# One of ScalarE's two passes in a time convolution moves to GpSimd

## The chip, the cores and the metric

The kernel runs on 1 core of one Trainium2 chip. Its time is device microseconds (us) of one execution. The engines are TensorE (PE; PEld is its weight load), VectorE (DVE), ScalarE (ACT), GpSimd (POOL) and SyncE (SP), which here only issues DMAs.

## The reference

Two layers of the same block act on x of shape (4, 512, 128, 64): batch, time, frequency, hidden. Each time step is a vector of D = 128 x 64 = 8192 values.

```
xn = layernorm(x);  k, v, r = xn@Wk, xn@Wv, sigmoid(xn@Wr)
x += (r * scan(decay, k*v)) @ Wo                      # attention-like part
x += gelu(conv3_over_frequency(layernorm(x)) + freq_b)
to = depthwise_conv3_over_time(layernorm(x)) + time_b # causal, one filter of 3 taps for each of the 8192 channels
x += layernorm(to)
x += gelu(x @ ffn_W1 + b1) @ ffn_W2 + b2
```

With z the centred and scaled x, the time convolution of channel c at time t is `tap2*z[t] + tap1*z[t-1] + tap0*z[t-2] + const`. "The first tap with its constant" is `tap2*z[t] + const`.

## The kernel before, in words

The 4 batches of 512 steps are cut into tiles of 128 steps: 16 tiles a layer, 32 in all. A tile of x lies in SBUF as `xt`, 128 partitions by 64 chunks (`CH`) by 128 steps; partition and chunk together are the 8192 channels, so each chunk has its own per-partition constants. Chunks are worked on in 8 groups of 8 (`NG`, `GC`). Everything is fp32. Each engine runs a program of its own, written in the order of its work, and they meet through semaphores alone.

A tile passes through these stages: attention output added and the frequency convolution (variable `s` over 10 steps), then statistics by a gram matrix on PE (`gram`, L692), then the time convolution, then statistics of its output, then the residual and the feed-forward part. While they run, PE also computes the projections and gram of the next tile (`project`, L702, L703, L692 with `pa`) in portions laid out by hand (`project_next`, with the counts in `D_A` during the time convolution).

Statistics end in the same short chain each time: DVE L441 to L454, the reciprocal root on GpSimd (L280, `rstd`), DVE L456, and a PE broadcast (L710). L280 is all that GpSimd does after its constants; it was written as a hardware loop over layers and one over tiles.

The time convolution of group s has these parts. DVE centres `xt` into `z[:, s % 2]` (L550) and scales it (L557), which increments `z_ready`; group 0 is done in two halves, the first straight from PSUM, with a copy of the rows to SBUF (L569) between them. ACT then makes for each of the 8 chunks two instructions in turn: `to = z*tap2 + const` into SBUF (`affine`, L302, 128x128), and `tap_ps = z*tap1`, shifted by one step, into PSUM (L342, 128x127). It saves the last two columns of z (L344) and increments `z_used`. DVE, one group behind, waits for `z_used`, adds the PSUM part to `to` (L611), adds the two columns from the tile before (L612), and adds the third tap in 8 instructions (L615), which increments `to_done`. PE waits for `to_done` and adds that group's gram into `pg` (L692). The order on DVE is: L550 and L557 of group s, then L611, L612 and L615 of group s-1.

Of the kernel before, what the change touches and what calls it, by code (L numbers as in the profile page):

```python
# [21 lines left out]
ALU = mybir.AluOpType  # L22
# [33 lines left out]
def build(nc, x_in, out, weights):  # L56
# [3 lines left out]
    with ExitStack() as ctx:  # L60
# [6 lines left out]
        def sem(name):  # L67
            return ctx.enter_context(nc.semaphore(name))
# [83 lines left out]
        x2_done = sem("x2_done")  # L152
        gram_done = sem("gram_done")
        to_done = sem("to_done")
        x3_done = sem("x3_done")
        high_done = sem("high_done")
        low_done = sem("low_done")
# [4 lines left out]

        block = ctx.enter_context(nc.Block())
        N_W_LOADS = 13

        def tile_loop(eng, body):

# [94 lines left out]
        @block.gpsimd  # L262
        def _(pool):
            nc.gpsimd.memset(ident[:, :], 0.0).then_inc(consts_set, 1)
            nc.gpsimd.memset(ones[:, :], 1.0).then_inc(consts_set, 1)
            nc.gpsimd.memset(stat[:, 15:16], -0.5).then_inc(consts_set, 1)
            nc.gpsimd.memset(to[:, 0, 0:T], 0.0).then_inc(consts_set, 1)
            nc.gpsimd.memset(to[:, CH + 1, 0:T], 0.0).then_inc(consts_set, 1)
            nc.gpsimd.memset(to[:, :, T:T + 1], 1.0).then_inc(consts_set, 1)
            nc.gpsimd.memset(xt[:, :, T:T + 1], 1.0).then_inc(consts_set, 1)  # L270
            nc.gpsimd.memset(xa[0][:, :, T:T + 1], 1.0).then_inc(consts_set, 1)
            nc.gpsimd.memset(xa[1][:, :, T:T + 1], 1.0).then_inc(consts_set, 1)
            pool.wait_ge(consts_set, 1)
            nc.gpsimd.affine_select(out=ident[:, :], in_=ident[:, :], compare_op=ALU.not_equal, fill=1.0,
                                    base=0, pattern=[[-1, P]], channel_multiplier=1).then_inc(consts_set, 1)
            with pool.Fori(0, LAYERS) as layer:
                def rstd(number):

                    pool.wait_ge(var_ready, number)  # L279
                    nc.gpsimd.tensor_tensor(stat[:, 6:7], stat[:, 5:6], stat[:, 15:16], ALU.pow).then_inc(rstd_ready, 1)  # L280

                for ln in range(2):
                    rstd(layer * LN_PER_LAYER + (ln + 1))
                with pool.Fori(0, TILES) as n:  # L284
                    for ln in range(LN_PER_TILE):
                        rstd(layer * LN_PER_LAYER + n * LN_PER_TILE + (2 + ln + 1))
        N_CONSTS = 10


        @block.scalar  # L290
        def _(act):
            def halves(s):

                return [(0, HC, 1), (HC, GC, 2)] if s == 0 else [(0, GC, s + 2)]

            def affine(dst, it, phase, s, scale, bias, also=None, part=None):

                for i0, i1, count in halves(s) if part is None else [(*part, s + 2)]:
                    act.wait_ge(z_ready, (it * 3 + phase) * ZS + count)
                    for i in range(i0, i1):  # L300
                        c = GC * s + i
                        last = nc.scalar.activation(dst(i), z[:, s % 2, i, :], ACT.Identity,  # L302
                                                    bias=bias[:, c:c + 1], scale=scale[:, c:c + 1])
                        if also is not None:
                            last = also(i)
                    if part is None or i1 == GC:
                        last.then_inc(z_used, 1)

            with act.Fori(0, LAYERS) as layer:

                act.wait_ge(w_loaded, (layer + 1) * (N_W_LOADS * 16))
                nc.scalar.activation(cols[0:STATE, 5:6], cols[0:STATE, 4:5], ACT.Exp).then_inc(prep_act, 1)
                act.wait_ge(prep_act, layer * 2 + 1)
                nc.scalar.activation(cols[0:STATE, 6:7], cols[0:STATE, 5:6], ACT.Exp, scale=-1.0).then_inc(prep_act, 1)

                def gate(ib):

                    act.wait_ge(gate_in, ib + 1)
                    nc.scalar.activation(rr, rr, ACT.Tanh, scale=0.5).then_inc(gate_done, 1)

                gate(layer * (TILES + 1))

                def tile(k, n, b):
                    it = layer * TILES + n

                    for s in range(NG + 2):
                        if s < NG:
                            affine(lambda i: to[:, 1 + GC * s + i, 0:T], it, 0, s, vec[:, G2], vec[:, B2])
                        for j in (2 * s - 3, 2 * s - 2):
                            if 0 <= j < NH:  # L330
                                act.wait_ge(conv_done, it * NH + (j + 1))
                                if j >= 2:
                                    act.wait_ge(x2_done, it * NH + (j - 1))
                                nc.scalar.activation(fo[:, j % 2, :], conv_ps[:, j % 2, :], ACT.Gelu_apprx_tanh,  # L334
                                                     bias=cols[:, 0:1]).then_inc(fo_done, 1)

                    for s in range(NG):

                        if s >= 2:
                            act.wait_ge(to_done, it * NG + (s - 1))  # L340
                        affine(lambda i: to[:, 1 + GC * s + i, 0:T], it, 1, s, tap[:, 2], tap[:, 3],
                               lambda i: nc.scalar.activation(tap_ps[:, s % 2, i, 1:T], z[:, s % 2, i, 0:T - 1],  # L342
                                                              ACT.Identity, scale=tap[:, 1, GC * s + i:GC * s + i + 1]))
                        nc.scalar.activation(ulast[:, GC * s:GC * (s + 1), :], z[:, s % 2, :, T - 2:T],  # L344
                                             ACT.Identity).then_inc(u_saved, 1)

                    def high(j):
                        act.wait_ge(x3_done, it * ZS + (1 if j == 0 else j // 2 + 2))
                        if j >= PARTS:
                            act.wait_ge(up_done, it * NU + 2 * (j - PARTS + 1))  # L350
                        for par in range(2):
                            own = slice(HID * par, HID * (par + 1))
                            nc.scalar.activation(x3_parts[j % PARTS][par][own, :].rearrange("p (c t) -> p c t", t=T),  # L353
                                                 xt[own, HC * j:HC * (j + 1), 0:T], ACT.Identity).then_inc(high_done, 1)

                    for s in range(NG + 2):
                        if s < 2:
                            affine(lambda i: z[:, s % 2, i, :], it, 2, s, vec[:, G4], vec[:, B4])
                        if s == 0:
                            high(0)  # L360
                            high(1)
                        if s >= 2:
                            for u in range(4 * (s - 2), 4 * (s - 1)):
                                act.wait_ge(up_done, it * NU + (u + 1))

                                if u >= 2:
                                    act.wait_ge(down_done, it * NU + (u - 1))
                                nc.scalar.activation(mid[:, u % 2], pf[:, u % 2], ACT.Gelu_apprx_tanh,  # L368
                                                     bias=cols[:, 1 + u % 2:2 + u % 2]).then_inc(mid_done, 1)
                                if u % 2 == 0 and s < NG:  # L370
                                    affine(lambda i: z[:, s % 2, i, :], it, 2, s, vec[:, G4], vec[:, B4],
                                           part=(u // 2 % 2 * HC, (u // 2 % 2 + 1) * HC))
                                if u % 2 == 1 and u // 2 + 2 < NH:
                                    high(u // 2 + 2)
                        if s == 4:
                            gate(layer * (TILES + 1) + n + 1)
                tile_loop(act, tile)
# [3 lines left out]
        def _(dve):  # L381
# [5 lines left out]
            with dve.Fori(0, LAYERS) as layer:  # L387
# [143 lines left out]
                def tile(k, n, b):  # L531
# [11 lines left out]
                    def zs(phase, s):  # L543

                        return (it * 3 + phase) * ZS + (s + 2)
# [50 lines left out]
                    for s in range(NG + 1):  # L596
# [9 lines left out]
                                normalise(x, GC * s, s, rows)  # L606
                        if g >= 0:
                            dve.wait_ge(z_used, zs(1, g))
                            cs = slice(GC * g, GC * (g + 1))
                            tg = to[:, 1 + GC * g:1 + GC * (g + 1), :]  # L610
                            link(v.tensor_tensor(tg[:, :, 1:T], tg[:, :, 1:T], tap_ps[:, g % 2, :, 1:T], ALU.add))  # L611
# [283 lines left out]
```

## Time and profile before

| | |
|---|---|
| median of 3 runs | 7311.83 us (7310.78 to 7314.26) |
| span of the profiled execution, first to last instruction | 7304.0 us |
| busy share of the span: PE, DVE, ACT, POOL | 89%, 72%, 69%, 1% |
| GpSimd instructions | 146 |

Of the profiled execution only the span is recorded. The median lies 7.8 us above it. A row of the timeline gives the start, the duration, the engine, the line, the operation, the tile written and the tiles read, the shape, and in brackets how long the engine was idle before it and what ended that. Engines overlap the end of one instruction with the start of the next, so a row's duration is longer than the step from its start to the next start; where instructions follow each other without a gap, the text counts with the step. A group of equal rows in a row is shown as one with its count.

### The profile page before, as it was taken

To read this page: it belongs to the slowest core of one execution; us is meant where nothing else is said; L and a number is where in the kernel's file an instruction comes from. 1 tells how busy PE (TensorE), PEld (TensorE's weight loads), DVE (VectorE), ACT (ScalarE), POOL (GpSimd) and SP (SyncE) were. 2 spreads that over 40 slices of the span, in tenths; PEclk is the share of its full clock that TensorE was granted. 3 is DMA by queue.
4 is the path that set the end of the run, shared out by engine and by line. 5 is a ranking of instruction groups with operands and counts; after the bars stand their busy time and mean duration, and the time that the engine had idled before them with its cause. 6 is when DMAs were issued, how large, how long until landed. Compare 5 with 4: busy or idle time off the path is not lost.

```text
span 7304.0 us, 106414 instructions
## 1 busy us (share of the span) xinstructions
PE 6495.6 (89%) x35308; PEld 4158.6 (57%) x35308; DVE 5227.8 (72%) x8793; ACT 5076.1 (69%) x11064; POOL 73.8 (1%) x146
## 2 busy tenths in 40 slices
PE   8888989888898888998889889898889898888988
PEld 5556645556555556555565556555566555555555
DVE  3777667777667776767747776767776777767677
ACT  2776677776767776767727776767766777767677
POOL 0000000000000000000000000000000000000000
PEclk9999999999999999999999999999999999999999
DMA  3211122211222212222222212122112222112221
GB/s 120 70 55 48 55 59 64 70 47 47 59 64 64 65 41 58 58 58 70 76 85 64 64 41 58 55 62 70 54 46 58 58 64 70 47 47 58 64 64 35
DMA packets 306909, 440.79 MB, mean 60 GB/s; under 512 B 8352, under 2 KB 271008, under 8 KB 271264
## 3 DMA queue, kind: packets, MB, share of 16 engines
q1 hardware_dynamic: 306336, 433.62, 20.5%
q8 instruction: 302, 4.95, 0.3%
q14 instruction: 271, 2.22, 0.1%
HBM read 299.38 MB, written 134.22 MB: 59 GB/s over the span
## 4 chain that ended last, share of the span: by engine, by line
issue 98%; POOL 1%; PE 1%; DVE 0%; POOLq 0%; ACT 0%; DVEq 0%; ACTq 0%
POOL stat L280 1%; PE py L843 0%; PE pf L827 0%; POOLq L284 0%; DVE z L557 0%; DVE xt L635 0%; ACT z L302 0%; POOLq L279 0%; DVE x_parts L651 0%; PE pf L752 0%; ACT x_parts L353 0%; ACT mid L368 0%; PE pg L710 0%; DVE states L493 0%; PE pg L716 0%
## 5 line engine op out<-in xcount | busy, mean ns | idle before, releaser
L302 ACT ACTIVATE to<-z,vec 128x128 f32<-128x128 f32 x2048 | 816.0, 481 | 863.2 <-DVE z L557 863.2
L843 PE MATMUL py<-mid,w_down 128*64 128x512 f32 x4096 | 1108.3, 618 | 227.1 <-DVE xt L635 158.9
L368 ACT ACTIVATE mid<-pf,cols 128x1024 f32<-128x1024 f32 x1024 | 1134.6, 1108 | 228.9 <-PE pf L827 221.6
L302 ACT ACTIVATE to<-z,tap 128x128 f32<-128x128 f32 x2048 | 986.4, 482 | 346.3 <-DVE z L557 346.3
L302 ACT ACTIVATE z<-z,vec 128x128 f32<-128x128 f32 x2048 | 836.5, 482 | 350.0 <-DVE z L557 344.7
L827 PE MATMUL pf<-x_parts,w_up_lo 128*128 128x512 f32 x2048 | 920.3, 449 | 56.0 <-DVE x_parts L651 56.0
L692 PE MATMUL pg<-to 128*128 128x129 f32 x4096 | 604.1, 308 | 383.5 <-DVE to L615 383.2
L651 DVE TENSOR_TENSOR x_parts<-xt,x_parts 64x512 fp32r<-64x512 f32 x1024 | 702.2, 686 | 248.6 <-ACT x_parts L353 224.9
L702 PE MATMUL pa<-xa,w_proj 128*128 128x128 f32 x4352 | 857.8, 279 | 13.9 <-issue 8.1
L703 PE MATMUL pa<-xa,w_proj 128*128 128x128 f32 x4352 | 853.2, 278 | 0.0
L692 PE MATMUL pa<-xa 128*128 128x129 f32 x4352 | 851.9, 278 | 0.0
L827 PEld LDWEIGHTS pf<-x_parts,w_up_lo 128*128 128x128 f32 x2048 | 384.2, 188 | 798.1 <-issue 621.9
L827 PE MATMUL pf<-x_parts,w_up_hi 128*128 128x512 f32 x2048 | 809.5, 395 | 0.0
L692 PEld LDWEIGHTS pg<-to 128*128 128x128 f32 x4096 | 552.6, 216 | 429.9 <-DVE to L615 292.6
L342 ACT ACTIVATE pf<-z,tap 128x127 f32<-128x127 f32 x2048 | 716.6, 350 | 0.0
L702 PEld LDWEIGHTS pa<-xa,w_proj 128*128 128x128 f32 x4352 | 684.0, 196 | 43.9 <-issue 38.8
L579 DVE TENSOR_TENSOR xt<-xt,pf 128x1024 f32<-128x1024 f32 x256 | 312.2, 1220 | 521.9 <-PE pf L752 519.4
L703 PEld LDWEIGHTS pa<-xa,w_proj 128*128 128x128 f32 x4352 | 671.9, 195 | 0.0
L692 PEld LDWEIGHTS pa<-xa 128*128 128x128 f32 x4352 | 670.3, 194 | 0.0
L353 ACT ACTIVATE x_parts<-xt 64x512 fp32r<-64x512 f32 x1024 | 639.6, 625 | 29.7 <-DVE xt L643 14.5
L787 PE MATMUL pf<-to,w_main 128*128 128x512 f32 x1024 | 571.4, 640 | 67.3 <-ACT mid L334 38.0
L557 DVE TENSOR_TENSOR z<-z,rows 128x1024 f32<-128x1024 f32 (+1 forms) x512 | 593.1, 1158 | 16.0
(115 smaller groups left out, 8455.0 us busy)
## 6 DMA issues: line engine op xcount, KB each, us to landing
xa<-x_dram SPq DMA_DIRECT2D x68, 1024.0 KB, 6.2
xa<-x_mid_dram SPq DMA_DIRECT2D x68, 1024.0 KB, 6.2
xt<-x_dram SPq DMA_DIRECT2D x64, 1024.0 KB, 6.1
x_mid_dram<-xt SPq DMA_DIRECT2D x64, 1024.0 KB, 5.1
xt<-x_mid_dram SPq DMA_DIRECT2D x64, 1024.0 KB, 6.2
out_dram<-xt SPq DMA_DIRECT2D x64, 1024.0 KB, 5.1
w_proj<-w_proj_dram SPq DMA_DIRECT2D x8, 2072.0 KB, 14.2
w_out<-w_out_dram SPq DMA_DIRECT2D x2, 2048.0 KB, 11.8
```

The lines of the kernel that those rows point to most:

```text
L302: last = nc.scalar.activation(dst(i), z[:, s % 2, i, :], ACT.Identity, bias=bias[:, c:c + 1], scale=scale[:, c:c + 1])
L342: lambda i: nc.scalar.activation(tap_ps[:, s % 2, i, 1:T], z[:, s % 2, i, 0:T - 1], ACT.Identity, scale=tap[:, 1, GC * s + i:GC * s + i + 1]))
L353: nc.scalar.activation(x3_parts[j % PARTS][par][own, :].rearrange("p (c t) -> p c t", t=T), xt[own, HC * j:HC * (j + 1), 0:T], ACT.Identit ...
L368: nc.scalar.activation(mid[:, u % 2], pf[:, u % 2], ACT.Gelu_apprx_tanh, bias=cols[:, 1 + u % 2:2 + u % 2]).then_inc(mid_done, 1)
L557: v.tensor_tensor(z[:, s % 2, i0:i1], z[:, s % 2, i0:i1], rstd, ALU.mult).then_inc(z_ready, 1)
L651: v.tensor_tensor(part[other, :].rearrange("p (c t) -> p c t", t=T), x[own, HC * j:HC * (j + 1), 0:T], part[own, :].bitcast(F32).rearrange ...
L692: return mm(bank[:, at:at + T + 1], x[:, c, 0:T], x[:, c, :], start=first, stop=last, **more)
L702: mm(pa[:, 0:T], w_proj[:, c, 0:P], x[:, i, 0:T], start=c == 0, stop=stop, skip_group_check=True)
L703: mm(pa[:, T:2 * T], w_proj[:, c, P:2 * P], x[:, i, 0:T], start=False, stop=stop, skip_group_check=True)
L787: mm(conv_ps[:, j % 2, :], w_main[:, :], to[:, c:c + HC, 0:T], start=True, stop=False)
L827: last = mm(pf[:, u % 2, par, :], w[:, k * P:(k + 1) * P], x3_parts[j % PARTS][par][:, :], start=i == 0, stop=i == 1)
L843: last = mm(py[HID * par:HID * (par + 1), j % 2, :], w_down[:, k, :], mid[:, u % 2, par, :], start=k == 0, stop=k == 1)
```

## The change

GpSimd computes `to = z*tap2 + const` as a `tensor_scalar` with two per-partition operands, 64 a tile, 2048 in all. ACT keeps L342 and L344. GpSimd signals each finished group by a new semaphore `to_begun`, for which DVE waits ahead of L611 beside its wait for `z_used`. GpSimd's loops are unrolled in the program, so that its waits are on constants.

```diff
-            with pool.Fori(0, LAYERS) as layer:
+            for layer in range(LAYERS):
                 def rstd(number):
...
                 for ln in range(2):
                     rstd(layer * LN_PER_LAYER + (ln + 1))
-                with pool.Fori(0, TILES) as n:
-                    for ln in range(LN_PER_TILE):
+                for n in range(TILES):
+                    it = layer * TILES + n
+                    rstd(layer * LN_PER_LAYER + n * LN_PER_TILE + (2 + 1))
+                    for s in range(NG):
+                        for i0, i1, count in [(0, HC, 1), (HC, GC, 2)] if s == 0 else [(0, GC, s + 2)]:
+                            pool.wait_ge(z_ready, (it * 3 + 1) * ZS + count)
+                            for i in range(i0, i1):
+                                c = GC * s + i
+                                last = nc.gpsimd.tensor_scalar(to[:, 1 + c, 0:T], z[:, s % 2, i, :], tap[:, 2, c:c + 1],
+                                                               tap[:, 3, c:c + 1], ALU.mult, ALU.add)
+                        last.then_inc(to_begun, 1)
+                    for ln in range(1, LN_PER_TILE):
                         rstd(layer * LN_PER_LAYER + n * LN_PER_TILE + (2 + ln + 1))
...
-                        affine(lambda i: to[:, 1 + GC * s + i, 0:T], it, 1, s, tap[:, 2], tap[:, 3],
-                               lambda i: nc.scalar.activation(tap_ps[:, s % 2, i, 1:T], z[:, s % 2, i, 0:T - 1],
-                                                              ACT.Identity, scale=tap[:, 1, GC * s + i:GC * s + i + 1]))
+                        for i0, i1, count in halves(s):
+                            act.wait_ge(z_ready, (it * 3 + 1) * ZS + count)
+                            for i in range(i0, i1):
+                                c = GC * s + i
+                                last = nc.scalar.activation(tap_ps[:, s % 2, i, 1:T], z[:, s % 2, i, 0:T - 1],
+                                                            ACT.Identity, scale=tap[:, 1, c:c + 1])
+                            last.then_inc(z_used, 1)
...
                             dve.wait_ge(z_used, zs(1, g))
+                            dve.wait_ge(to_begun, it * NG + (g + 1))
```

## Rows read from the trace of the kernel before

**Rows 1.** The page, busy time of each engine, share of the span, instructions

```profile
PE 6495.6 (89%) x35308; PEld 4158.6 (57%) x35308; DVE 5227.8 (72%) x8793; ACT 5076.1 (69%) x11064; POOL 73.8 (1%) x146
```

**Rows 2.** Who waited for whom: us in total, times, longest us

```profile
PE pg L692 <- DVE to L615: 383.2, 239, 4.4
...
DVE to L611 <- ACT pf L342: 112.0, 64, 2.1
```

**Rows 3.** Timeline of DVE, time convolution of one tile, its start and groups 0 to 2

```profile
1958.31 0.42 DVE L569 COPY rows<-pg 128x256 f32<-128x256 f32 x1
...
1961.35 1.23 DVE L557 TENSOR_TENSOR z<-z,rows 128x1024 f32<-128x1024 f32 x1
1963.94 1.21 DVE L611 TENSOR_TENSOR to<-to,pf 128x1016 f32<-128x1016 f32 x1 [1.37 <-ACT pf L342]
...
1967.54 1.23 DVE L550 TENSOR_TENSOR z<-xt,rows 128x1024 f32<-128x1024 f32 x1
1968.80 1.23 DVE L557 TENSOR_TENSOR z<-z,rows 128x1024 f32<-128x1024 f32 x1
1969.94 1.21 DVE L611 TENSOR_TENSOR to<-to,pf 128x1016 f32<-128x1016 f32 x1
1971.18 0.18 DVE L612 TENSOR_TENSOR to<-to,head 128x16 f32<-128x16 f32 x1
1971.28 2.17 DVE L615 SCALAR_TENSOR_TENSOR to<-z,tap,to 128x126 f32<-128x126 f32 x8
1973.54 1.23 DVE L550 TENSOR_TENSOR z<-xt,rows 128x1024 f32<-128x1024 f32 x1
```

**Rows 4.** Timeline of DVE, the last two groups of the same tile

```profile
1999.91 1.21 DVE L611 TENSOR_TENSOR to<-to,pf 128x1016 f32<-128x1016 f32 x1
...
2001.25 2.16 DVE L615 SCALAR_TENSOR_TENSOR to<-z,tap,to 128x126 f32<-128x126 f32 x8
2005.55 1.21 DVE L611 TENSOR_TENSOR to<-to,pf 128x1016 f32<-128x1016 f32 x1 [2.13 <-ACT pf L342]
```

**Rows 5.** Timeline of ACT, the same tile: its start, and group 2

```profile
1958.42 0.50 ACT L302 ACTIVATE to<-z,tap 128x128 f32<-128x128 f32 x1 [8.40 <-DVE z L557]
...
1970.75 0.48 ACT L302 ACTIVATE to<-z,tap 128x128 f32<-128x128 f32 x1
1971.14 0.35 ACT L342 ACTIVATE pf<-z,tap 128x127 f32<-128x127 f32 x1
1971.43 0.48 ACT L302 ACTIVATE to<-z,tap 128x128 f32<-128x128 f32 x1
...
1975.48 0.20 ACT L344 ACTIVATE rows_b<-z 128x16 f32<-128x16 f32 x1
1976.06 0.49 ACT L302 ACTIVATE to<-z,tap 128x128 f32<-128x128 f32 x1 [0.37 <-DVE z L557]
```

**Rows 6.** Timeline of PE, the same tile: a gram in mid-stage, and the last two

```profile
1979.50 3.47 PE L692 MATMUL pg<-to 128*128 128x129 f32 x16 [2.60 <-DVE to L615]
...
2003.47 2.05 PE L692 MATMUL pg<-to 128*128 128x129 f32 x16 [0.59 <-DVE to L615]
2005.36 0.39 PE L702 MATMUL pa<-xa,w_proj 128*128 128x128 f32 x2
...
2008.48 0.39 PE L692 MATMUL pa<-xa 128*128 128x129 f32 x2
2009.11 2.05 PE L692 MATMUL pg<-to 128*128 128x129 f32 x16 [0.24 <-DVE to L615]
```

**Rows 7.** Busy time in a stretch (groups 0 to 6): us, then each engine's busy us and count, PE clock

```profile
1963.94:1999.91 35.97, 25.12 (x185) 24.17 (x186) 35.01 (x72) 33.74 (x103) 0.00 (x0) 0.91 0.13 38
```

**Rows 8.** Groups of GpSimd instructions: count | busy us, mean ns of one | idle before

```profile
L280 POOL TENSOR_TENSOR stat<-stat 128x1 f32<-128x1 f32 x132 | 72.3, 548 | 7207.4 <-DVE stat L452 7207.4
L274 POOL TENSOR_SCALAR_AFFINE_SELECT ident<-ident 128x128 f32<-128x128 f32 x1 | 0.3, 293 | 0.0
```

**Rows 9.** Timeline of GpSimd at the start: two equal memsets in a row

```profile
0.74 0.20 POOL L264 MEMSET ident<- 128x128 f32 x1 [0.29 <-POOLq L860]
0.88 0.20 POOL L265 MEMSET ones<- 128x128 f32 x1
```

**Rows 10.** Groups of DVE instructions: L454 runs beside GpSimd's L280, L456 does not

```profile
L456 DVE TENSOR_SCALAR diag<-ident,stat 128x128 f32<-128x128 f32 x132 | 37.8, 287 | 61.2 <-POOL stat L280 61.2
L454 DVE TENSOR_SCALAR diag<-ident,stat 128x128 f32<-128x128 f32 x132 | 36.6, 277 | 0.4 <-issue 0.4
```

More of the change, by code:

```diff
@@ L154, in build @@
         to_done = sem("to_done")
+        to_begun = sem("to_begun")
         x3_done = sem("x3_done")
@@ L164, in build @@
         N_W_LOADS = 13
+        N_CONSTS = 10
         def tile_loop(eng, body):
@@ L283, in _ @@
                     rstd(layer * LN_PER_LAYER + (ln + 1))
-                with pool.Fori(0, TILES) as n:
-                    for ln in range(LN_PER_TILE):
+                for n in range(TILES):
[10 more added lines that the diff above has]
+                    for ln in range(1, LN_PER_TILE):
                         rstd(layer * LN_PER_LAYER + n * LN_PER_TILE + (2 + ln + 1))
-        N_CONSTS = 10
         @block.scalar
@@ L294, in halves, with affine @@
                 return [(0, HC, 1), (HC, GC, 2)] if s == 0 else [(0, GC, s + 2)]
-            def affine(dst, it, phase, s, scale, bias, also=None, part=None):
+            def affine(dst, it, phase, s, scale, bias, part=None):
                 for i0, i1, count in halves(s) if part is None else [(*part, s + 2)]:
@@ L303, in affine @@
                                                     bias=bias[:, c:c + 1], scale=scale[:, c:c + 1])
-                        if also is not None:
-                            last = also(i)
                     if part is None or i1 == GC:
```

## The prediction

> **What bounds the kernel now.** I read the page's busy shares first [rows 1]. PE leads with 89%, but that is an average over stages, and GpSimd is idle, so the shares alone would call the move free. The table of waits comes next [rows 2]: in the time convolution PE waits for DVE (383.2 us), and DVE waits for ACT 112.0 us in 64 waits, two a tile, 32 x (1.37 + 2.13). The timelines of one tile say where. In mid-stage DVE goes through a group in 6.00 us, from the L611 at 1963.94 to that at 1969.94, with no idle time behind L611 of group 0 [rows 3]; six such periods fill the stretch to 1999.91, 35.97 us, in which DVE is busy 35.01 and ACT 33.74 [rows 4, 7]. ACT ends each group just in time, with 0.37 us idle for DVE's z [rows 5]. So DVE sets the period of the middle; ACT holds DVE up only at the two ends, 1.37 us ahead of the first L611 and 2.13 ahead of the last [rows 3, 4]. PE has slack in the middle and almost none at the end (0.24 us ahead of the last gram) [rows 6].
>
> **What the change removes.** An L302 and L342 pair steps by 0.68 us, of which L302 is 0.39 (1970.75 to 1971.14) [rows 5]. Removing 8 a group takes 3.1 us from ACT's 5.4, 64 x 32 x 0.39 = 800 us of ACT's issue over the run. On the path it can give at most the two waits, 3.5 us a tile. The second is not all to be had: PE's projection ahead of the last gram runs from 2005.36 to about 2008.8 (its last row starts at 2008.48), and the gram starts at 2009.11 [rows 6], so beyond the shift of the whole stage only 0.3 us is left before PE itself is late. The gain's ceiling is therefore 1.37 + 0.3 = 1.7 us a tile, 54 us in all, not 112.
>
> **What it adds on GpSimd.** Eight instructions a group, each q us. The trace has no such instruction, so q is bounded from both sides [rows 8]: below by the 128x128 affine select, one stream read and one written, 0.293 us; above by L280, with two inputs and a power, 0.548. Back-to-back memsets start 0.14 us apart and last 0.20 [rows 9], so the bare step could be under the duration; against that, the new instruction reads two per-partition operands besides its stream. I take the middle, q = 0.42: in kind it is nearer the select, in number of operands nearer L280. Eight take 3.4 us, well inside 6.00. If nothing else happened, GpSimd would not be late.
>
> **What it adds for DVE.** Some four of every five microseconds of DVE in this stage are instructions that read two SBUF tensors: L550, L557, L612 and L615. Only L611 (one input in PSUM) and the copy L569 (from PSUM) are not. Now GpSimd streams z from SBUF at the same time. The cost of that is bounded by nothing (both run at full speed) and by full exclusion (GpSimd's 8q and DVE's two-input time add up). The nearest rows are mild: L454 keeps 277 ns beside the first part of L280, against 287 for L456 alone [rows 10]. But L454 reads one stream and L280 one element, so this excludes neither. I take exclusion, by judgement, since two engines reading SBUF in long streams is what this change brings and these rows lack. The Trainium skill (SBUF — State Buffer, section Who interferes with whom) speaks for the same side: a VectorE instruction with two SBUF inputs and a GpSimd instruction that reads SBUF use the same interface, whoever comes second is blocked until the other ends, and none of this kernel's rows shows such a pair. By that rule the sum is the one that follows; without it the sum is the ceiling of gain above.
>
> The sum with exclusion, a tile:
> - Start. GpSimd's first z is there at about 1958.4, like ACT's [rows 5]. From there to the end of L557 of group 1, 1962.58, DVE has 4.2 us, less 0.42 of L569 that can lie beside GpSimd. L611 of group 0 comes at 1958.4 + 3.8 + 8q instead of 1963.94: 8q - 1.8.
> - Middle, six periods. Only L611's 1.2 us lie beside GpSimd; the other 4.8 add to 8q. A period becomes 4.8 + 8q in place of 6.0: 6 x (8q - 1.2). It makes no difference who gets precedence: if DVE runs on and GpSimd starves, DVE stands at its wait for `to_begun` for the same time.
> - End, from L611 of group 6 to that of group 7. The second now follows after 2.3 us (L612 and L615, up to 2003.41) and 8q, in place of 5.64 [rows 4]: 8q - 3.3.
> - Together 64q - 12.3. With q = 0.42 that is +14.6 us a tile, 467 us in 32.
>
> PE's idle time in each group grows by about 2.2 us. The clock is at 0.91 in the middle now, and a gram that took 2.05 us at full clock took 3.47 when it had idled 2.60 and the clock was lower [rows 6, 7]. In mid-stage this is hidden, since PE has slack. Behind the last gram it isn't: 1.4 us for it if the clock is low, and up to 3.2 more for the five projection chunks ahead of the broadcast, which take 3.2 at full clock. Between 0 and 4.6 us a tile I take 1.0, as the low level is the exception in this stage before: 32 us.
>
> Costed at nothing: DVE's added wait (waits ahead of L611 leave no gap now, 1968.80 + 1.23 to 1969.94 [rows 3]; 0.1 us each would be 26 us), and GpSimd's unrolled program, some 2,300 instructions in 7300 us. Its reciprocal roots stand behind its last group, which DVE needed before them anyway, so they aren't late. Of the DMAs none is moved; stores and loads of `xt` shift with the tile. The next thing late is ordinary: the whole tile's chain behind L615 shifts, PE's grams with it, and no other engine fills the gap.
>
> Sum: 7304.0 + 467 + 32 = 7803 us of span, 7811 with the 7.8 us between span and median. With q = 0.293 and no clock cost, 64q - 12.3 = 6.5, +206: 7518. With q = 0.548 and 4.6 for the clock, 22.8 + 4.6 = 27.4, +877: 8189. Those are the likeliest case's own bounds.
>
> **Rivals.**
> 1. *No interference (faster).* GpSimd and DVE stream side by side. Then the waits for ACT vanish and nothing replaces them as long as 8q is under 6.0: 7312 - 54 = 7258. For it speaks that L454 is not stretched [rows 10]; against it, only how small that overlap is. The point of decision: how much of a GpSimd instruction excludes DVE. At 12.3 / 64 = 0.19 us of exclusion per instruction the change is neutral, below that it gains. Chance 0.16.
> 2. *Short exclusion.* GpSimd excludes DVE only while it streams its 128 columns, near that 0.19 us; a memset's step less its fixed part is of this order (0.14 us between starts [rows 9]). Then 64 x 0.14 - 12.3 is below zero and held by PE at -54, 64 x 0.25 - 12.3 = +3.7 us a tile gives +118: 7258 to 7430, about 7320. Chance 0.10. The Trainium skill (GPSIMD Engine Reference, section 3.1) puts a tight one-input loop at 1.8 cycles an element, from which 128 elements are an estimated 0.19 us: by that and exclusion the change would be neutral.
> 3. *GpSimd is slow.* An instruction with two per-partition operands, or one that must hand over to DVE and back, costs 0.6 to 0.75 us, above both rows. With exclusion at 0.65, 41.6 - 12.3 = 29.3 us a tile, +938: 8250. Without exclusion it bounds the stage only from 0.75 on. Chance 0.12.
> 4. *The forecast*, exclusion with q of 0.29 to 0.55: 7811, chance 0.62.
>
> That ACT's relief helps elsewhere I leave out: its next stage begins with 8 us and more of waiting for DVE's z as it is [rows 5].
>
> **How the numbers follow.** What a measurement tells from no change is 0.2%, 15 us. Faster by more: case 1 and a part of case 2, 0.19. Within: 0.04, from case 2. Slower: cases 3 and 4 and the rest of 2, 0.77. Cases of both signs count, so the range reaches to case 1, 7240, and above to 8150, leaving out the top of case 4 and most of case 3's far half, about 0.1. The likeliest case's own range is 7518 to 8189.
>
> **What would show it.** Right: DVE's L612, L615, L550 and L557 in the time convolution lie further apart or last longer than 0.27 and 1.23 us, or DVE stands before L611 for GpSimd; the period from L611 to L611 is 4.8 + 8q, about 8.2; GpSimd rows start about 0.42 apart where DVE is in L611; and outside this stage every row is as before. Wrong: a period still 6.0 with DVE never idle (case 1), a period equal to 8q with DVE rows unchanged and waits for GpSimd (GpSimd slow by itself), or a stage that is shorter but a tile that isn't (PE's projection, the last gram).

## The result, and the profile after

The changed kernel takes 7422.46 us, median of 4 runs (7413.58 to 7428.89), beside 7311.31 (7307.76 to 7314.26) for the kernel before: 1.0152 times as long, 95% interval 1.0137 to 1.0166, or 111 us. The direction was forecast, the size was not: 7811, more than four times the loss, with a range that began below and ended far above. The profiled execution spans 7421.3 us, 117 more than before.

Line numbers have moved: L611 is now L625, L615 L629, L612 L626, L550 L563, L557 L570, L692 L706; the new GpSimd instruction is L294. The page of the changed kernel, busy times, then the largest group on GpSimd:

```profile
PE 6531.1 (88%) x35308; PEld 4199.9 (57%) x35308; DVE 5328.6 (72%) x8793; ACT 4294.3 (58%) x9016; POOL 1169.7 (16%) x2194
...
L294 POOL TENSOR_SCALAR to<-z,tap 128x128 f32<-128x128 f32 x2048 | 1095.5, 551 | 566.6 <-DVE z L570 566.6
```

ACT lost 782 us of busy time, near the 800 of issue forecast. DVE executes the same 8793 instructions and is busy 100.8 us longer [rows 1]. Most of the loss is therefore in DVE's own instructions; its waits grow in two places and shrink in a third, and nearly cancel (table below). Its wait ahead of the PSUM add fell, and ends with another engine than in [rows 2]; PE waits longer for DVE. Who waited for whom, changed kernel:

```profile
PE pg L706 <- DVE to L629: 461.2, 205, 5.4
...
DVE to L625 <- POOL to L294: 82.9, 64, 2.2
```

The timeline of DVE in one tile, start and two periods, answers to [rows 3]; the last two groups to [rows 4]:

```profile
1989.96 0.72 DVE L563 TENSOR_TENSOR z<-xt,rows 128x512 f32<-128x512 f32 x1
1990.71 0.82 DVE L570 TENSOR_TENSOR z<-z,rows 128x512 f32<-128x512 f32 x1
1991.46 1.21 DVE L563 TENSOR_TENSOR z<-xt,rows 128x1024 f32<-128x1024 f32 x1
1992.71 1.27 DVE L570 TENSOR_TENSOR z<-z,rows 128x1024 f32<-128x1024 f32 x1
1996.14 1.21 DVE L625 TENSOR_TENSOR to<-to,pf 128x1016 f32<-128x1016 f32 x1 [2.16 <-POOL to L294]
...
2002.54 1.21 DVE L625 TENSOR_TENSOR to<-to,pf 128x1016 f32<-128x1016 f32 x1
2003.78 0.28 DVE L626 TENSOR_TENSOR to<-to,head 128x16 f32<-128x16 f32 x1
2003.98 2.42 DVE L629 SCALAR_TENSOR_TENSOR to<-z,tap,to 128x126 f32<-128x126 f32 x8
2006.49 1.30 DVE L563 TENSOR_TENSOR z<-xt,rows 128x1024 f32<-128x1024 f32 x1
2007.83 1.22 DVE L570 TENSOR_TENSOR z<-z,rows 128x1024 f32<-128x1024 f32 x1
2008.97 1.21 DVE L625 TENSOR_TENSOR to<-to,pf 128x1016 f32<-128x1016 f32 x1
...
2034.96 1.20 DVE L625 TENSOR_TENSOR to<-to,pf 128x1016 f32<-128x1016 f32 x1
2036.20 0.28 DVE L626 TENSOR_TENSOR to<-to,head 128x16 f32<-128x16 f32 x1
2036.40 2.42 DVE L629 SCALAR_TENSOR_TENSOR to<-z,tap,to 128x126 f32<-128x126 f32 x8
2039.25 1.21 DVE L625 TENSOR_TENSOR to<-to,pf 128x1016 f32<-128x1016 f32 x1 [0.43 <-POOL to L294]
```

A period is 6.43 us in place of 6.00. The 0.43 is spread: L626 0.28 for 0.18, eight L629 2.42 for 2.17, L563 1.30 for 1.23. L625, whose second input is in PSUM, and L570, which runs when GpSimd is done, are untouched. At the start DVE waits 2.16 for GpSimd where it waited 1.37 for ACT. GpSimd's own rows in that start, three single instructions, then the eight of a later group in one row, and the last of these eight alone:

```profile
1990.12 0.88 POOL L294 TENSOR_SCALAR to<-z,tap 128x128 f32<-128x128 f32 x1
1990.99 1.93 POOL L294 TENSOR_SCALAR to<-z,tap 128x128 f32<-128x128 f32 x1
1992.90 1.41 POOL L294 TENSOR_SCALAR to<-z,tap 128x128 f32<-128x128 f32 x1
...
2002.73 4.00 POOL L294 TENSOR_SCALAR to<-z,tap 128x128 f32<-128x128 f32 x8 [2.81 <-DVE z L570]
...
2006.26 0.47 POOL L294 TENSOR_SCALAR to<-z,tap 128x128 f32<-128x128 f32 x1
```

Set beside DVE's rows: the instruction of 1.93 us lies over a whole L563 of 1.21 and ends just behind the start of the L570 that follows. Each of the three ends some 0.3 us behind the end of a DVE instruction, so in the start GpSimd gets at most one instruction in per boundary between two of them; at the boundary at 1991.46 it gets none in. Undisturbed it starts one every 0.43 us.

The timeline of PE, last two grams, answers to [rows 6]:

```profile
2039.33 1.95 PE L706 MATMUL pg<-to 128*128 128x129 f32 x16
2044.46 1.95 PE L706 MATMUL pg<-to 128*128 128x129 f32 x16
```

DVE's last L629 ends at 2042.8, the last gram starts at 2044.46 with no idle time of PE before it: PE is still at its projection. From the starts of the timeline, means over all 32 tiles, us: "start" from the stage's first DVE instruction to the first PSUM add, "middle" the six periods, "last" the gap to the eighth PSUM add, "gram" from there to DVE's first statistic.

| kernel | start | middle | last | gram |
|---|---|---|---|---|
| before | 6.96 | 35.97 | 5.63 | 5.65 |
| after | 7.97 | 38.61 | 4.29 | 6.90 |

+1.0, +2.6, -1.3 and +1.25: 3.5 us a tile, 113 us in 32. The rest, from that statistic to the next tile's start, is 167.5 us in both (mean without the crossing between the two layers).

### The profile page after: what moved, and what is told of

It is laid out like the page before. It is cut to its first block and busy times, and to the rows that moved or that the text cites. A ratio compares the mean times of both kernels' runs of the same rounds, so it can differ in the third digit from the quotient of the medians.

```text
span 7421.3 us, 106463 instructions
## 1 busy us (share of the span) xinstructions
PE 6531.1 (88%) x35308; PEld 4199.9 (57%) x35308; DVE 5328.6 (72%) x8793; ACT 4294.3 (58%) x9016; POOL 1169.7 (16%) x2194
## 3 DMA queue, kind: packets, MB, share of 16 engines
q14 instruction: 274, 2.24, 0.1%
## 5 line engine op out<-in xcount | busy, mean ns | idle before, releaser
L354 ACT ACTIVATE pf<-z,tap 128x127 f32<-128x127 f32 x2048 | 618.0, 353 | 1143.9 <-DVE z L570 1143.9
L294 POOL TENSOR_SCALAR to<-z,tap 128x128 f32<-128x128 f32 x2048 | 1095.5, 551 | 566.6 <-DVE z L570 566.6
L706 PE MATMUL pg<-to 128*128 128x129 f32 x4096 | 625.4, 315 | 461.9 <-DVE to L629 461.2
L282 POOL TENSOR_TENSOR stat<-stat 128x1 f32<-128x1 f32 x132 | 72.7, 551 | 5662.2 <-DVE stat L465 5662.2
L706 PEld LDWEIGHTS pg<-to 128*128 128x128 f32 x4096 | 574.9, 224 | 503.3 <-DVE to L629 324.1
L706 PE MATMUL pa<-xa 128*128 128x129 f32 x4352 | 858.1, 279 | 0.0
L716 PEld LDWEIGHTS pa<-xa,w_proj 128*128 128x128 f32 x4352 | 693.8, 199 | 43.6 <-issue 38.1
L717 PEld LDWEIGHTS pa<-xa,w_proj 128*128 128x128 f32 x4352 | 679.8, 197 | 0.0
L706 PEld LDWEIGHTS pa<-xa 128*128 128x128 f32 x4352 | 677.7, 196 | 0.0
```

Of the source, the lines that this page charges most:

```text
L294: last = nc.gpsimd.tensor_scalar(to[:, 1 + c, 0:T], z[:, s % 2, i, :], tap[:, 2, c:c + 1], tap[:, 3, c:c + 1], ALU.mult, ALU.add)
L354: last = nc.scalar.activation(tap_ps[:, s % 2, i, 1:T], z[:, s % 2, i, 0:T - 1], ACT.Identity, scale=tap[:, 1, c:c + 1])
L706: return mm(bank[:, at:at + T + 1], x[:, c, 0:T], x[:, c, :], start=first, stop=last, **more)
L716: mm(pa[:, 0:T], w_proj[:, c, 0:P], x[:, i, 0:T], start=c == 0, stop=stop, skip_group_check=True)
L717: mm(pa[:, T:2 * T], w_proj[:, c, P:2 * P], x[:, i, 0:T], start=False, stop=stop, skip_group_check=True)
```

## The experiments

**Theory A**: a GpSimd instruction that reads SBUF and a VectorE instruction that reads two SBUF tensors do not stream together. GpSimd waits for the whole VectorE instruction, VectorE only for a short part of GpSimd's. **Theory B**, the rival: the losses have other causes (any GpSimd access including writes, a price per instruction, the longer program, ScalarE reading the same z). Each kernel ran beside the kernel before on the same chip, whose median there was 7305 to 7307.

**Which accesses collide.** e1 changes one instruction of the changed kernel, so that GpSimd only writes (cut to the instruction):

```diff
-last = nc.gpsimd.tensor_scalar(to[:, 1 + c, 0:T], z[:, s % 2, i, :], tap[:, 2, c:c + 1], tap[:, 3, c:c + 1], ...)
+last = nc.gpsimd.memset(to[:, 1 + c, 0:T], 0.5)
```

> GpSimd writes a constant into to in place of reading z (the first tap and its constant are left out; 64 memsets of 128x128 a tile). Theory A: it is the reads of SBUF that collide, a GpSimd instruction that reads SBUF and a VectorE instruction that reads two SBUF tensors wait for each other. Then everything goes back: eight L629 in 2.17 us, a period of 6.00, no wait for GpSimd at the start, and with ScalarE relieved 7250 to 7265 us. Theory B: any GpSimd access, writes too, holds VectorE up: eight L629 stay at 2.3 us or more, the period at 6.2 or more, 7340 or more.

7244.18 us, 0.9916 (0.9899 to 0.9932), a little under the 7250 to 7265 expected. The start falls to 5.51 with no wait. Timelines of DVE and GpSimd in e1, start and first period:

```profile
1948.12 1.22 DVE L562 TENSOR_TENSOR z<-xt,rows 128x1024 f32<-128x1024 f32 x1
...
1950.52 1.21 DVE L624 TENSOR_TENSOR to<-to,pf 128x1016 f32<-128x1016 f32 x1
...
1951.85 2.17 DVE L628 SCALAR_TENSOR_TENSOR to<-z,tap,to 128x126 f32<-128x126 f32 x8
```

```profile
1948.26 0.65 POOL L294 MEMSET to<- 128x128 f32 x4 [1.15 <-DVE z L569]
1950.66 1.23 POOL L294 MEMSET to<- 128x128 f32 x8 [1.75 <-DVE z L569]
```

The start decides: four memsets, 0.15 us apart, lie wholly beside L562, which reads two SBUF tensors and takes its undisturbed 1.22. There writes and such reads don't collide, and Theory B's first form falls. The 2.17 of eight L628 (the third tap) decide nothing, though the expectation named them: the eight memsets of a group take 1.23 us, lie beside L624, and are over as L628 begins.

e2 lets DVE take the broadcast rows from PSUM at the start:

```diff
-scale(centre(src, c + HC, 0, HC, GC, rows), 0, HC, GC, rows)       # group 0, second half
+scale(centre(src, c + HC, 0, HC, GC, later), 0, HC, GC, later)     # later = pg[:, 2 * T:4 * T]
-normalise(x, GC * s, s, rows)
+normalise(x, GC * s, s, pg[:, 2 * T:4 * T] if s == 1 else rows)
```

> The changed kernel, but VectorE's centring and scaling of the second half of group 0 and of group 1 of the time convolution take the rows from PSUM in place of SBUF, so that they read one SBUF tensor; nothing else moves. Theory A: GpSimd's instructions of group 0 run at 0.43 us each (the longest instruction falls from 1.93 us to under 0.9), VectorE no longer waits for GpSimd at the start (2.16 us to under 0.3), the middle keeps 6.43, total about 70 us under the changed kernel, 7350. Theory B (the slow start has another cause: ScalarE reading the same z, or first instructions): start and total unchanged, 7422.

7334.47 us, 1.0041 (1.0026 to 1.0055), 88 us under the changed kernel where about 70 were expected. The stage's start is 5.49 us. Timeline of GpSimd in e2, groups 0 to 2:

```profile
1964.73 3.51 POOL L294 TENSOR_SCALAR to<-z,tap 128x128 f32<-128x128 f32 x8 [2.70 <-DVE z L570]
1968.89 3.98 POOL L294 TENSOR_SCALAR to<-z,tap 128x128 f32<-128x128 f32 x8 [0.65 <-DVE z L570]
1975.30 3.98 POOL L294 TENSOR_SCALAR to<-z,tap 128x128 f32<-128x128 f32 x8 [2.43 <-DVE z L570]
```

Group 0 takes 3.51 us for eight, 0.43 each. The DVE instructions beside it have the shapes that they had, and take the 0.69 and 1.22 us that they take undisturbed; only their second operand has moved. ScalarE reads the same z as before. The middle keeps 3.98 a group.

e5 does the same for the third tap, in the middle:

```diff
-in1=tg[:, i, 2:T], op0=ALU.mult, op1=ALU.add)
+in1=tap_ps[:, g % 2, i, 2:T], op0=ALU.mult, op1=ALU.add)
```

> The changed kernel, but the third tap (L629) adds to the PSUM part instead of to the sum in SBUF (so the first two taps are left out of columns 2 and up of the result), and reads one SBUF tensor. Theory A: eight L629 go from 2.42 to 2.2 us or less with GpSimd beside them at 0.43 each in place of 0.56, the period from 6.43 to about 6.15, total 7360 to 7380. Theory B: rows and total as in the changed kernel, 7422.

7335.2 us, 1.0039 (1.0025 to 1.0053): 87 us off. The period is 6.06, GpSimd's eight take 3.45 there, and the start keeps its 7.94. It gained more than expected. Two causes are in the rows: the form with a PSUM operand is itself shorter (2.13 for eight against 2.17 undisturbed), and DVE's wait ahead of the eighth PSUM add falls from 0.43 to 0.18, since GpSimd is done earlier. e2 and e5 together show that both losses are collisions with the instructions that read two SBUF tensors, each where it was seen.

**How long each holds the other.** e7 gives GpSimd four instructions of 512 columns a group, twice the columns in half the instructions:

```diff
-for i in range(i0, i1):
+for i in [h for h in (0, HC) if i0 <= h < i1]:
...
+    for dst in (mid[:, s % 2, i // HC, :].rearrange("p (c t) -> p c t", t=T), to[:, 1 + c:1 + c + HC, 0:T]):
+        last = nc.gpsimd.tensor_scalar(dst, z[:, s % 2, i:i + HC, :], ...)
```

> GpSimd's part in another cut: per group four instructions of 512 columns in place of eight of 128 (each half of z twice, once into to with the constants of the half's first chunk, once into a buffer nobody reads, so the result's first tap is wrong): twice the columns, half the instructions. In the changed kernel a colliding instruction of 128 columns costs VectorE 0.08 us (0.43 us a period over some 5.3 of them). If that is a fixed price of a handover, about three collide here and the period is 6.2 to 6.3, the total about 7350 plus what the start costs. If the price goes with the columns, as it must if VectorE is held for as long as GpSimd streams, each costs about 0.3 and the period is 6.8 to 7.2, the total 7550 or more.

7554.94 us, 1.0339 (1.0322 to 1.0357), as expected for a price that goes with the columns. Timelines of GpSimd and of DVE in e7, one group:

```profile
2036.10 0.77 POOL L296 TENSOR_SCALAR mid<-z,tap 128x512 f32<-128x512 f32 x1 [3.85 <-DVE z L572]
2036.85 0.77 POOL L296 TENSOR_SCALAR to<-z,tap 128x512 f32<-128x512 f32 x1
2037.60 0.90 POOL L296 TENSOR_SCALAR mid<-z,tap 128x512 f32<-128x512 f32 x1
2038.48 0.89 POOL L296 TENSOR_SCALAR to<-z,tap 128x512 f32<-128x512 f32 x1
```

```profile
2035.91 1.20 DVE L627 TENSOR_TENSOR to<-to,pf 128x1016 f32<-128x1016 f32 x1
2037.15 0.48 DVE L628 TENSOR_TENSOR to<-to,head 128x16 f32<-128x16 f32 x1
2037.56 2.99 DVE L631 SCALAR_TENSOR_TENSOR to<-z,tap,to 128x126 f32<-128x126 f32 x8
...
2043.04 1.20 DVE L627 TENSOR_TENSOR to<-to,pf 128x1016 f32<-128x1016 f32 x1
```

Beside L627 a 512-column instruction follows the last after 0.75 us; one of 128 columns did after 0.43. So 384 columns cost 0.32 us, 0.83 ns each, and 128 columns are 0.11 us of streaming in 0.43 of instruction. This period is 7.13: 1.13 more than 6.00, over the three instructions that don't lie beside L627, 0.38 each. In the changed kernel it was 0.43 over the five to six that don't lie beside L625, some 0.08 each. The difference, 0.30 for 384 columns, is the rate of streaming. So the price goes with the columns and not with the instructions. The reading that fits both is that DVE is held while GpSimd streams and not for the other 0.32 us of its instruction; where in the instruction those 0.32 lie, no row shows.

e4 uses that: GpSimd takes only chunks 0 to 2 of each group, which lie beside L625.

```diff
+ON_POOL = {s: (0, 1, 2) for s in range(NG)}       # both engines take their chunks from this
```

> GpSimd takes chunks 0 to 2 of each group, ScalarE keeps the first tap of the other five. Theory A: three instructions at 0.43 fit beside L625, the one VectorE instruction with an input in PSUM, so the period is back at 6.00 to 6.05; at the start three instructions are done in 3.2 us, before VectorE wants them, and ScalarE is 1.2 us earlier: 7311 less 1.2 to 1.5 us a tile, 7260 to 7275. Theory B (a price per GpSimd instruction wherever it lies): three eighths of the loss of the changed kernel, 7350.

7286.33 us, 0.9977 (0.9966 to 0.9987): a gain, 18 us where 30 to 45 were expected. The start is 6.21, as DVE still waits 0.40 us for ACT there, the middle 36.53 (6.09 a period: the third instruction still reaches into L626), last and gram 10.88 against 11.28.

**The program's form.** c_unrolled is the kernel before with its two GpSimd loops as Python loops.

> Control: the kernel before with GpSimd's loops written out and no work moved. Within 0.2% of 7305 by every theory that puts the loss in the stage of the time convolution; more would show a price of the longer program itself.

7305.57 us, 0.9998 (0.9988 to 1.0008). The written-out program costs nothing.

**Where the end's gain went.** e6 and b3 change the counts of `D_A` alone (the line is cut to them), in the changed kernel and in the one before:

```diff
-D_A = (10, 2, 2, 2, 4, 4, 5, 5)
+D_A = (10, 3, 3, 3, 4, 4, 5, 2)
```

> The changed kernel with three chunks of TensorE's projection moved from ahead of the last gram of the time convolution to the groups 1 to 3 (D_A from 10,2,2,2,4,4,5,5 to 10,3,3,3,4,4,5,2). Theory A says that the 1.35 us which the last gap of VectorE gives back are lost because TensorE is still at its projection: the last gram then starts with VectorE's last third tap, 1.5 to 1.7 us a tile earlier, 50 us off the changed kernel, about 7365. If TensorE's lateness there is not what holds the tile, 7415 as before.

7377.44 us, 1.0099 (1.0082 to 1.0116), 45 us less than the changed kernel: gram is 5.65 again. PE's projection was what held the end.

> Control: the kernel before with the same shift of the projection and nothing else. VectorE's chain sets the stage there and the last gram waits for it, so both theories expect no change, within 0.2% of 7305.

7333.48 us, 1.0038 (1.0023 to 1.0052): slower, against both theories. Start, middle and last are as before; gram is 6.34 in the mean, but 5.65 in 17 of 32 tiles. Timeline of PE in b3, the last gram of two tiles, and then the stretch of each (us, PE's busy us and count, PE clock, DMA share, GB/s):

```profile
679.65 2.05 PE L692 MATMUL pg<-to 128*128 128x129 f32 x16 [2.24 <-DVE to L615]
...
1126.38 3.69 PE L692 MATMUL pg<-to 128*128 128x129 f32 x16 [2.25 <-DVE to L615]
```

```profile
679.65:681.70 2.05, 2.05 (x18) 1.00 0.00 0
1126.40:1130.10 3.70, 3.70 (x18) 0.54 0.01 4
```

Of the 32 last grams 15 took 3.05 to 3.69 us, where before all took 2.05. With the filler gone, PE idles 2.24 us ahead of the last gram in every tile. In 15 of them it then has a granted clock of 0.53 to 0.64, so most of the gram runs at 1.2 GHz, where nothing hides it; in the others the clock stays at 1.00. Filler there is worth having unless DVE comes as early as PE.

**A version for what GpSimd is good for here.** It should work only where ACT held DVE up: groups 0 and 7 (b2). The other three versions build on this one (cut to what differs):

```diff
+ON_POOL = {0: (0, 1, 2, 3), NG - 1: (0, 1, 2, 3, 4)}   # b2, b1; b4 and b5 have (0, 1, 2, 3, 4, 5) in group 0
+# and e2's rows from PSUM; b1, b4: D_A as in e6; b5: (10, 2, 3, 3, 4, 4, 5, 3)
```

> GpSimd takes the first tap only where ScalarE held VectorE up, chunks 0 to 3 of group 0 and 0 to 4 of group 7, and VectorE takes the rows of groups 0 and 1 from PSUM so that GpSimd isn't held up at the start. Theory A: start 1.37 us earlier, middle 6.00 a group, the end held by TensorE but for 0.3: 7305 less 54, about 7252. If the changed kernel lost its time to anything spread over GpSimd's instructions rather than to where they collide, the gain is less than half of that.

7268.26 us, 0.9950 (0.9934 to 0.9967), 37 us of the 54 expected. The start is 6.03, DVE still waits 0.46 for ACT, which keeps four of eight first taps there; last and gram together are 11.13, 0.15 less than before: the gain of 1.83 in the last gap is lost to PE.

> b2 and the shift of the projection together. Theory A: both waits of VectorE for ScalarE are gone, 1.37 and 2.13 us a tile, less 0.1 to 0.2 for GpSimd's reads beside the last group: about 3.3 us a tile, 7305 less 105, 7200. If TensorE is not the one that holds the end, the same as b2.

7219.97 us, 0.9886 (0.9869 to 0.9902), 85 us of the 105 expected. Gram is 5.73; DVE still waits 0.46 us at the start, as in b2.

> b1 with chunks 0 to 5 of group 0 on GpSimd in place of 0 to 3: ScalarE's part of group 0 ends 0.77 us earlier, the 0.46 us that VectorE still waits for it are gone, GpSimd needs 6 x 0.43 = 2.6 us there and is in time. 0.4 us a tile off b1: 7205 to 7210.

7196.73 us, 0.9849 (0.9833 to 0.9866): 110 us less than before, more than expected. Start 5.49, middle 35.95, last 3.80, gram 5.73, 3.3 us a tile. Timeline of DVE in b4, the last two groups:

```profile
1972.56 1.20 DVE L634 TENSOR_TENSOR to<-to,pf 128x1016 f32<-128x1016 f32 x1
1973.79 0.27 DVE L635 TENSOR_TENSOR to<-to,head 128x16 f32<-128x16 f32 x1
1973.99 2.33 DVE L638 SCALAR_TENSOR_TENSOR to<-z,tap,to 128x126 f32<-128x126 f32 x8
1976.35 1.21 DVE L634 TENSOR_TENSOR to<-to,pf 128x1016 f32<-128x1016 f32 x1
```

The price of the collisions is in the 0.27 (undisturbed 0.18) and the 2.33 (undisturbed 2.17), about 0.25 us, and it is paid in one group of eight.

> b4 with the projection as 10,2,3,3,4,4,5,3: one chunk more ahead of the last gram. If TensorE's clock ahead of the last gram isn't at risk, 0.4 to 0.7 us a tile slower than b4 (7220 to 7230), since TensorE arrives later there.

7207.12 us, 0.9863 (0.9846 to 0.9879): slower than b4 as expected, by 10 us where 13 to 23 were. Gram is 6.00.

## Why the prediction was right and where it was wrong

- **DVE bounds the middle, ACT only the two ends.** Right: e1 gives the middle 36.05 and takes both waits away.
- **q between 0.29 and 0.55, 0.42 taken.** 0.43 start to start when undisturbed. Right.
- **Exclusion.** Right in its kind: reads of SBUF by both, not writes (e1), and only with DVE's second input in SBUF (e2, e5). The Trainium skill's rule (SBUF — State Buffer, section Who interferes with whom) names the same pairs. But it has the one that comes second blocked for the other's whole instruction, and here that holds in one direction only: GpSimd is (1.93 us over an L563), DVE is held for 0.08 us of a 0.43 us instruction. The measurement decides.
- **The step that failed: "A period becomes 4.8 + 8q in place of 6.0".** It charged DVE with GpSimd's whole instructions. What DVE pays is about their streaming, 0.08 us measured where 128 columns at e7's rate are 0.11, and only for the five to six that lie outside L625: 6.43, not 8.2. Of the 14.6 us a tile forecast, this term was 6 x 2.2 = 13.0; it measured 2.6. "It makes no difference who gets precedence" failed with it: the two take turns, and most of each GpSimd instruction costs DVE nothing.
- **Start, 8q - 1.8 = +1.6.** Measured +1.0, by another working: DVE isn't slowed (four instructions lengthened by 0.2 us in all), GpSimd is starved and DVE then waits for it. Once DVE waits, GpSimd runs at full pace: the second four of group 0 come 0.43 apart.
- **End.** 8q - 3.3 gave +0.1 for the gap, by adding GpSimd's work to DVE's 2.3 us of two-input instructions. Measured -1.3: the two lie beside each other, and DVE waits only 0.43 for the rest. The limit that the prediction set for the gain, PE's projection ahead of the last gram, then took 1.25 back, which e6 confirms.
- **PE's clock, 32 us.** Nothing: last grams take 1.95 us in every tile of the changed kernel, since PE comes to them from its projection, and the rest of a tile is unchanged.
- **The rivals.** "Short exclusion" had the mechanism nearest; the measured time lies at the very top of its 7258 to 7430, 100 us above its 7320. But its sum would need 0.25 us an instruction for that, against some 0.08 measured, so that is luck. Its point of decision was wrong: it put the neutral price at 0.19 us per instruction, out of a sum in which the price to DVE and the length of GpSimd's work were one number. With 0.08 in it, that sum lets a period fall below 6.00, which DVE's own work doesn't allow: the change should have gained, and it lost 111 us. They are two numbers: DVE's price sets the middle, GpSimd's starvation the start.
- **The range** held the time, but only because it was stretched to the rival of the other sign; the likeliest case's own range, from 7518, did not.

## What to carry to other kernels

Ask of each pair of instructions on VectorE and GpSimd how many SBUF operands VectorE has, and price the two directions apart: here VectorE lost about GpSimd's streaming, and GpSimd up to VectorE's whole instruction. Work given to GpSimd belongs beside VectorE instructions with an operand in PSUM, and an operand that is in PSUM anyway can stay there to make such room. Relieve an engine only where it is waited for, and look at once at who is late next: here 48 of the 85 us of b1 appeared only when TensorE's filler was moved as well.

## What the runs showed of the hardware

- GpSimd's `tensor_scalar` with two per-partition operands: 0.43 us start to start for 128 columns, 0.75 for 512, so 0.32 us fixed and 0.83 ns a column. Its memsets of 128 columns start 0.15 us apart (eight in 1.23 us in e1), beside a VectorE instruction with two SBUF inputs too.
- VectorE's centring and scaling take the same time with the rows in PSUM as in SBUF (1.22 us for 1024 columns).
- TensorE, left to idle 2.24 us ahead of a gram, ran it at 3.05 to 3.69 us in 15 of 32 tiles of b3 and at 2.05 in the others; what tells these tiles apart was not found.
